# A decoder layer on eight cores: eight places for the first eight weight tiles, and orders of all engines drawn anew

**Profiler page.** The page is one execution under the profiler, slowest core; times in us unless marked ns, Lnnn a source line. Parts: engine busy times, 40 slices in busy tenths (PEclk is TensorE's granted clock), DMA queues, the critical chain, the costliest instruction groups (busy, mean ns, idle before and its releaser), DMA issues.

```text
span 409.2 us, 6986 instructions; the slowest of 8 cores (401.8 to 409.2 us)
## 1 busy us (share of the span) xinstructions
PE 375.0 (92%) x2272; PEld 194.7 (48%) x2272; DVE 308.9 (75%) x694; ACT 274.4 (67%) x582; POOL 176.4 (43%) x204
## 2 busy tenths in 40 slices
PE   2897999999999999999997869979999989999991
PEld 2343555545555465455555424221233537767650
DVE  2558858998699787776768697857884567999984
ACT  3559999888787764464936503746767886879741
POOL 8205346544435436222552410244210344869862
PEclk9999999999999999999998968977999999999997
DMA  7864666966857450355140110330000000000011
GB/s 201 254 186 142 181 128 163 167 180 157 208 127 172 143 91 17 58 102 122 28 77 2 46 31 2 91 105 25 1 2 0 2 1 2 2 1 2 2 51 51
DMA packets 43151, 33.98 MB, mean 83 GB/s; under 512 B 30312, under 2 KB 34792, under 8 KB 42988
## 3 DMA queue, kind: packets, MB, share of 16 engines
q1 hardware_dynamic: 43116, 33.54, 33.4%
HBM read 22.50 MB, written 1.05 MB: 58 GB/s over the span
## 4 chain that ended last, share of the span: by engine, by line
PE 75%; DVE 7%; ACT 7%; DMA 6%; issue 2%; SPq 1%; POOL 1%; POOLq 0%; ACTq 0%; DVEq 0%
PE bank L395 22%; PE bank L492 10%; PE bank L1431 10%; PE bank L1446 7%; PE bank L456 7%; PE bank L1138 6%; PE bank L406 3%; DMA r_stage<-in_w_kv 3%; PE bank L1104 3%; PE bank L1122 3%; PE bank L440 2%; DVE c_mx L1259 2%; DMA r_wo<-in_down_scales 2%; DVE r_w L647 1%; PE bank L1155 1%
## 5 line engine op out<-in xcount | busy, mean ns | idle before, releaser
L395 PE MATMUL bank<-r_w,r_x_parts 128*128 128x512 f16 x504 | 113.4, 379 | 1.1 <-DVE r_qk L681 1.1
L395 PEld LDWEIGHTS bank<-r_w,r_x_parts 128*128 128x128 f16 x504 | 48.9, 98 | 56.9 <-ACT r_raw L535 1.0
L1259 DVE TENSOR_REDUCE c_mx<-bank 128x1 f32<-128x512 f32 x64 | 41.6, 684 | 11.4 <-PE bank L1104 10.9
L492 PE MATMUL bank<-r_wo,r_out_t 128*128 128x512 f16 x192 | 46.7, 383 | 0.0
L1193 ACT ACTIVATE r_scores<-bank 128x512 f32<-128x512 f32 x64 | 35.6, 597 | 14.7 <-PE bank L1122 14.3
L607 POOL TENSOR_TENSOR a_rno<-a_ssq,a_neg_half 128x8 f32<-128x8 f32 x16 | 27.6, 1728 | 37.0 <-DVE a_ssq L675 36.8
L647 DVE SCALAR_TENSOR_TENSOR r_w<-r_stage,r_w 128x256 f16<-128x256 f32 x64 | 34.1, 586 | 10.7 <-ACT r_w L516 10.6
L555 ACT ACTIVATE r_scores<-bank,a_a_bias,a_a_scale 128x256 f32<-128x256 f32 x64 | 31.1, 582 | 7.7 <-PE bank L440 7.7
L1138 PE MATMUL bank<-r_scores,c_vT 128*32 128x512 f32 x128 | 34.3, 618 | 0.9 <-ACT r_scores L1193 0.8
L1142 PE MATMUL bank<-r_scores,c_ones 128*32 128x512 f32 x128 | 34.3, 618 | 0.0
L516 ACT ACTIVATE r_w<-r_stage 128x256 f16<-128x256 f32 x64 | 29.0, 518 | 7.9 <-DMA r_stage<-in_w_qg 5.5
(11 more groups left out here) (167 smaller groups left out, 750.1 us busy)
## 6 DMA issues: line engine op xcount, KB each, us to landing
r_stage<-in_w_qg SPq DMA_DIRECT2D x16, 384.0 KB, 4.5
r_stage<-in_w_kv SPq DMA_DIRECT2D x16, 384.0 KB, 5.0
r_stage<-in_w_o SPq DMA_DIRECT2D x16, 256.0 KB, 3.3
r_stacks<-r_ctx SPq DMA_DIRECT2D x48, 32.0 KB, 2.7
r_wo<-in_down_scales SPq DMA_DIRECT2D x1, 1408.0 KB, 8.4
xs<-in_x SPq DMA_DIRECT2D x2, 512.0 KB, 8.2
r_ctx<-in_ctx SPq DMA_DIRECT2D x4, 256.0 KB, 6.8
out<-r_stage SPq DMA_DIRECT2D x4, 256.0 KB, 2.0
```

The lines of the kernel that those rows point to most:

```text
L395: ins = nc.tensor.matmul(pp[t][:], xT[a][:, kt, b * T + t * P:b * T + (t + 1) * P], w[k % 2][:, c, kt, kind * 512:(kind + 1) * 512], start ...
L492: ins = nc.tensor.matmul(y[t][:], oT[:, op, h, t * P:(t + 1) * P], wo[k % 2][:, wp, h, :], start=(begins and h == 0 and n == 0), stop=(END ...
L1259: nc.vector.tensor_reduce(mx[:, u % 2, j:j + 1], score[j % 2][:], AXX, ALU.max, negate=True).then_inc(s_mx, 1)
```

**Starting point.**

- time, median of 3: 409.96 us (409.86 to 410.51)
- the profiled execution: 410.99 us, span of its slowest core 409.2 us
- spans of the eight cores: 401.8 to 409.2 us
- busy in the span: TensorE, VectorE, ScalarE, GpSimd: 375.0, 308.9, 274.4, 176.4 us
- read from HBM in the span: 22.50 MB
- one weight tile of w_qg or w_kv: 384 KB, about 4.5 to 5 us from issue to landing

**Task.**

```python
def attn(tokens, Wqg, Wkv, Wo, ls_iaw, ls_hws):      # 16 heads, DK = 64, DV = 128
    queries, gates = split(tokens @ Wqg)
    keys, values = split(tokens @ Wkv)
    queries, keys, values = l2norm(queries), l2norm(keys), l2norm(values)
    sim = einsum('bhid,bhjd->bhij', queries, keys)
    r = 1.0 / (exp(ls_iaw) + 1.0)
    attn = square(relu(1.0 - r * (1.0 - sim)))
    aggr = einsum('bhij,bhjd->bhid', attn, values)
    out = tanh_norm(aggr) * tanh(silu(gates)) * exp(ls_hws)
    return out @ Wo

x = layernorm(x + attn(x, ...))
x = layernorm(x + xattn(x, ctx, ctx, gamma))         # softmax attention over channels, 8 heads
x = layernorm(x + ffn(x, ...))                       # 4-bit weights with group scales, 1408 hidden, rms norm
```

**Modification.** The first eight weight tiles get eight places of their own: the four stage places, and four more in the regions of the values (two), of the raw queries and of the squares, which nothing has used by then. Their loads wait for nothing. Tiles 8 to 11 wait until the tile eight numbers earlier has been split, and later tiles wait for the one four numbers earlier, as before. Beside this, the lists of calls of all five engines are replaced by others. The same calls are made, apart from a few extra waits in the lists.

```diff
     STAGES = 4
     stage = mem.view("stage", [P, STAGES, HG * HC])
-    slots = [stage[:, i, :] for i in range(STAGES)]
+    opening = [mem.view(region, [P, HG * HC], at=at) for region, at in
+               (("v", 0), ("v", 4 * HG * HC), ("raw", 0), ("squares", 0))]
+    slots = [stage[:, i, :] for i in range(STAGES)] + opening
+    SLOTS = len(slots)
...
-    s_stage = [sem(f"stage_loaded{i}") for i in range(STAGES)]
+    s_stage = [sem(f"stage_loaded{i}") for i in range(SLOTS)]
...
+    def slot(n):
+
+        return n if n < SLOTS else n % STAGES
+
+    def loads(n):
+
+        return 1 if n < SLOTS else (n - SLOTS) // STAGES + 2
+
...
             kind, i, kt, m = ALL_STAGES[n]
-            after(sp, s_wlo, n - STAGES + 1)
+            if n >= SLOTS:
+                sp.wait_ge(s_wlo, n - (STAGES if n >= SLOTS + STAGES else SLOTS) + 1)
...
-            act.wait_ge(s_stage[n % STAGES], 16 * (n // STAGES + 1))
+            act.wait_ge(s_stage[slot(n)], 16 * loads(n))
...
 # sync engine
-            self_load_weights(0); self_load_x(0); self_load_ls(); self_load_weights(3); self_load_scales()
-            cross_load_gamma(); self_load_weights(2); self_load_weights(1); cross_load_ctx(1); self_load_x(1)
-            cross_load_ctx(0); self_load_weights(4); self_load_weights(5); self_load_weights(6)
+            self_load_ls(); self_load_x(0); cross_load_gamma(); self_load_x(1); self_load_weights(0)
+            self_load_weights(1); self_load_weights(4); self_load_weights(2); self_load_weights(3)
+            self_load_scales(); self_load_weights(6); self_load_weights(5); self_load_weights(7)
...
 # TensorE
-            self_transpose_x(0, 0); self_broadcast_ls(); self_transpose_scales(); self_transpose_x(0, 1)
-            self_project_slice(2, 0, 0); self_project_slice(2, 1, 0); self_project_slice(0, 0, 0)
+            self_broadcast_ls(); self_transpose_x(0, 0); self_transpose_x(0, 1); self_transpose_x(1, 0)
+            self_project_slice(2, 0, 0); self_project_slice(2, 1, 0); self_project_slice(1, 0, 0)
...
 # ScalarE
-            self_split(0); self_x_high(0, 0); self_exp_ls(); self_copy_scales(); self_x_high(0, 1)
-            self_split(1); self_split(2); self_split(3); cross_ctx_high(0); cross_ctx_high(1); self_split(4)
+            self_exp_ls(); self_x_high(0, 0); self_x_high(0, 1); self_split(0); self_split(1)
+            self_x_high(1, 0); self_split(2); self_split(3); self_split(4); self_split(5); self_split(6)
+            self_split(7); cross_ctx_high(0); cross_ctx_high(1); self_split(8); self_chunk(0, 0, 0)
...
 # VectorE
-            self_split(0); self_x_low(0, 0); self_factors(); self_x_low(0, 1); self_split(1); self_split(2)
+            self_factors(); self_x_low(0, 0); self_x_low(0, 1); self_split(0); self_split(1); self_x_low(1, 0)
```

More of the change, by code:

```diff
@@ L1597, in _ @@
[L1597 to L1601, removed]
@@ new lines, in _ @@
+            cross_scores(0, 9); cross_scores(0, 10); cross_scores(0, 11); cross_scores(0, 12)
+            self_transpose_o(7, 0, False, None); cross_scores(0, 13); cross_scores(0, 14)
+            self_transpose_o(7, 1, False, None); cross_scores(0, 15); self_project_out(7, 0, 0)
+            self_project_out(7, 1, 0); cross_scores(1, 0); cross_scores(1, 1); cross_transpose_maxima(0)
+            self_project_out(7, 1, 1); self_project_out(7, 0, 1); cross_scores(1, 2)
+            self_project_out(7, 0, 2); self_project_out(7, 0, 3); cross_scores(1, 3); cross_scores(1, 4)
@@ new lines, in _ @@
+            cross_scores_T(0, 0); cross_scores_T(0, 1); self_project_out(7, 1, 2); self_project_out(7, 1, 3)
+            cross_scores_T(0, 2); cross_scores(1, 5); cross_scores(1, 6); cross_scores_T(0, 3)
+            cross_scores_T(0, 4); cross_weigh(0, 1); cross_scores_T(0, 5); cross_scores(1, 7)
+            cross_scores(1, 8); cross_scores_T(0, 6); cross_weigh(0, 3); cross_scores_T(0, 7)
+            cross_scores_T(0, 8); cross_weigh(0, 5); cross_scores(1, 9); cross_scores_T(0, 9)
+            cross_scores_T(0, 10); cross_weigh(0, 7); cross_scores(1, 10); cross_scores(1, 11)
@@ new lines, in _ @@
+            cross_weigh(1, 9); cross_scores_T(1, 12); cross_scores(2, 14); cross_scores(2, 15)
+            cross_scores_T(1, 13); cross_weigh(1, 11); cross_scores(3, 0); cross_scores(3, 1)
+            cross_scores_T(1, 14); cross_scores_T(1, 15); cross_weigh(1, 13); cross_scores(3, 2)
+            cross_transpose_maxima(2); cross_scores(3, 3); cross_weigh(1, 15); cross_scores(3, 4)
+            cross_scores(3, 5); cross_scores_T(2, 0); cross_scores_T(2, 1); cross_scores(3, 6)
+            cross_pick_sums(1); cross_scores(3, 7); cross_scores_T(2, 2); cross_scores(3, 8)
@@ new lines, in _ @@
+            cross_scores_T(2, 3); cross_weigh(2, 1); cross_scores_T(2, 4); cross_scores(3, 9)
+            cross_weigh(2, 3); cross_scores(3, 10); cross_scores_T(2, 5); cross_scores_T(2, 6)
+            cross_spread(1); cross_scores_T(2, 7); cross_scores(3, 11); cross_scores(3, 12)
+            cross_scores_T(2, 8); cross_weigh(2, 5); cross_scores_T(2, 9); cross_scores_T(2, 10)
+            cross_scores(3, 13); cross_scores(3, 14); cross_weigh(2, 7); cross_scores_T(2, 11)
+            cross_scores_T(2, 12); cross_scores(3, 15); cross_weigh(2, 9); cross_scores_T(2, 13)
@@ new lines, in _ @@
+            cross_transpose_maxima(3); cross_scores_T(2, 14); cross_weigh(2, 11); ffn_transpose_x(0)
+            cross_scores_T(2, 15); cross_weigh(2, 13); cross_scores_T(3, 0); cross_scores_T(3, 1)
+            ffn_transpose_x(1); cross_weigh(2, 15); cross_scores_T(3, 2); cross_scores_T(3, 3)
+            cross_weigh(3, 1); ffn_group_sums(0, 0); cross_scores_T(3, 4); ffn_group_sums(0, 1)
+            cross_scores_T(3, 5); cross_pick_sums(2); cross_weigh(3, 3); ffn_group_sums(0, 2)
+            ffn_group_sums(0, 3); cross_weigh(3, 5); cross_scores_T(3, 6); ffn_group_sums(1, 0)
@@ new lines, in _ @@
+            self_split(7); cross_ctx_high(0); cross_ctx_high(1); self_split(8); self_chunk(0, 0, 0)
+            self_split(9); self_split(10); self_chunk(0, 0, 1); self_chunk(0, 1, 0); self_gates(0, 0)
+            self_gates(0, 1); self_copy_scales(); self_x_high(1, 1); self_chunk(0, 1, 1); self_split(11)
+            act.wait_ge(attention.s_ssq, 3); self_chunk(1, 0, 0); self_split(12); self_split(13)
+            act.wait_ge(attention.s_ssq, 4); self_chunk(1, 0, 1); self_split(14); self_chunk(1, 1, 0)
@@ new lines, in _ @@
+            ffn_scale_even(8, 0); ffn_scale_even(8, 1); ffn_scale_even(8, 2); ffn_bend(6)
+            ffn_scale_even(8, 3); ffn_scale_even(9, 0); ffn_scale_even(9, 1); ffn_scale_even(9, 2)
+            ffn_bend(7); ffn_hidden_high(6); ffn_hidden_high(7); ffn_scale_even(9, 3); ffn_x_high(3)
+            ffn_scale_even(10, 0); ffn_bend(8); ffn_scale_even(10, 1); ffn_scale_even(10, 2)
+            ffn_scale_even(10, 3); ffn_hidden_high(8); ffn_scale_even(11, 0); ffn_bend(9)
+            ffn_scale_even(11, 1); ffn_scale_even(11, 2); ffn_scale_even(11, 3); ffn_bend(10)
@@ L1860, in _ @@
+            ffn_scale_even(20, 2); ffn_hidden_high(16); ffn_mean_square(1); ffn_bend(17)
+            ffn_scale_even(20, 3); ffn_hidden_high(17); ffn_scale_even(21, 0); ffn_scale_even(21, 1)
+            ffn_bend(18); ffn_scale_even(21, 2); ffn_scale_even(21, 3); ffn_bend(19); ffn_hidden_high(18)
+            ffn_bend(20); ffn_hidden_high(19); ffn_bend(21); ffn_hidden_high(20); ffn_hidden_high(21)
+            ffn_mean_square(2); ffn_mean_square(3)
         @block.gpsimd
@@ L1881, in _ @@
-            self_scale_gate(4, 1); self_norm_scale(6, 0); self_norm_scale(6, 1); self_aggregate_rsqrt(5, 0)
-            pool.wait_ge(attention.s_pp, 40); ffn_constants(); self_scale_gate(5, 0)
+            pool.wait_ge(attention.s_rel, 4); self_key_factors(1); self_aggregate_rsqrt(0, 0)
+            self_aggregate_rsqrt(0, 1); self_scale_gate(0, 0); self_norm_scale(2, 0); self_norm_scale(2, 1)
+            cross_ctx_low(2); self_scale_gate(0, 1); self_key_factors(2); self_aggregate_rsqrt(1, 0)
@@ L1883, in _ @@
+            self_aggregate_rsqrt(4, 0); pool.wait_ge(attention.s_rel, 20); self_key_factors(5)
+            self_scale_gate(4, 0); self_norm_scale(6, 0); self_aggregate_rsqrt(4, 1); self_scale_gate(4, 1)
+            self_norm_scale(6, 1); pool.wait_ge(attention.s_pp, 40); ffn_constants()
+            self_aggregate_rsqrt(5, 0); self_scale_gate(5, 0)
             pool.wait_ge(attention.s_rel, 24); self_key_factors(6); self_norm_scale(7, 0)
-            self_aggregate_rsqrt(5, 1); self_scale_gate(5, 1); self_norm_scale(7, 1); self_key_factors(7)
@@ L1911, in _ @@
+            ffn_product(19); ffn_add_halves(20, 0); ffn_add_halves(20, 1); ffn_product(20)
+            ffn_add_halves(21, 0); ffn_add_halves(21, 1); ffn_product(21); ffn_inverse_deviation(1)
+            ffn_inverse_root_mean_square(2); ffn_inverse_root_mean_square(3); ffn_inverse_deviation(2)
+            ffn_inverse_deviation(3)
         @block.vector
@@ new lines, in _ @@
```

(55 more changed lines are left out.)

636 lines of the change are left out of this document (267 added, 369 removed).

**Effect.** Slower: a run takes 0.53% more time than it did.

| | before | after |
|---|---|---|
| time, median in the same session | 410.5 us | 412.9 us |
| ratio to before (95% interval) | | 1.0053 (1.0029 to 1.0076) |
| profiled execution, span of its slowest core | 410.99, 409.2 us | 412.66, 410.9 us |
| first slice of the projections starts (median of 8 cores) | 11.0 us | 14.5 us |
| last slice starts | 29.4 us | 31.2 us |

The 410.5 and the 412.9 us are medians of 11 runs each in that session. Ratios leave out runs in which the granted clock of a die was low, and in one later comparison, of four kernels, it was low on all eight cores of the chip (a mean of 0.87 to 0.92, where it is 0.96 to 0.98 here) and the kernel before took 437.2 us, so nothing is concluded from its times.

What follows compares the result with a forecast made beforehand. The first weights' projections were taken as bound first by transfers, then by TensorE. From 410.0 us, 1.0 for the opening and 0.8 for the transfer at 40 us were subtracted, giving 408.2 us, range 404.0 to 413.0 us.

Steps and rivals of the forecast that it cites:

- projections begin near 12 us: Opening: first weight tiles land behind 1 MB of x, so projections begin somewhat later, near 12 us.
- the 1 MB of x ahead of the weights: Opening: x is issued ahead of the weights; the later start gives back about 1.3 us of the projections' gain.
- then nearly without stall, 2.3 us less: First projections: 27 matmuls at 217 ns run nearly without stall, 5.9 us instead of 8.12, 2.3 us less.
- 1 us of gain: Opening: 2.3 us saved on the 27 matmuls, less about 1.3 us for the later start, leaves 1 us.
- 0.8 us for the weight transfer at 40 us: Chain at 40 us: loads running further ahead hide some of a 3.51 us weight transfer, counted as 0.8 us.
- the freed loads: Opening: loads 4 to 7 no longer wait on splits; loads running further ahead should hide some transfer time.
- The late orders, counted as zero: From 350 us: redrawn orders can move TensorE's idle 9.7 us of 60 either way by a few us; counted zero.
- strongest danger: Attention splits or evictions and last-stage downs: new orders make TensorE wait some 4 us more, giving 412.5 us; slower 0.30.

**Why the prediction missed the direction: the new head of the lists.**

The prediction was 408.2 us, faster; the changed kernel takes 412.9 us, 0.53% slower than before (ratio 1.0053, 95% 1.0029 to 1.0076). The time lies inside the range (404.0 to 413.0 us); the direction was wrong. Times of stages below are medians of the eight cores in one profiled execution of each kernel.

**The main cause is the head of the new lists.** The first unit's projections run as 24 slices of three matmuls, and three things at the start delay the first of them: the factors (scalars of the attention) come first on VectorE, both halves of x are loaded ahead of weight tile 0, and a third transpose of x comes ahead of the first slice. With only these undone (tile 0 loaded and split first, the factors and the third transpose later), and all else of the change kept, the ratio is 0.9975 (0.9937 to 1.0013). With only this head put into the kernel before, it is 1.0113 (1.0058 to 1.0169). The first slice starts at 11.0 us before, at 14.5 us after, at 11.1 us with the head repaired and at 15.0 us with the new head alone. So the head decides the sign; the clock in a later stage, below, is a second part.

**How it delays, in the profile of the kernel after.**

```profile
2.42 6.92 POOL L1239 MEMSET r_stacks<- 1x8192 f16 x1
...
3.44 5.93 DVE L777 TENSOR_SCALAR a_els<-a_els 128x16 f32<-128x16 f32 x1 [2.45 <-ACT a_els L516]
```

The first factor instruction works on 128x16 elements and takes 0.17 us wherever it starts behind the memset. Here it starts inside it and lasts until the memset is over, at 9.34 us. The low part of x(0, 0), a VectorE step that TensorE's transposes are held for, comes behind it on the same engine at 9.98 us. From there the chain runs through the transpose of x(0, 1), its high and its low part, and the transpose of x(1, 0) to the first slice at 14.50 us. The Trainium skill, "SBUF — State Buffer", section "Who interferes with whom", says that VectorE's `tensor_scalar` can enter a two-port mode in which it and a GpSimd instruction exclude each other for a whole instruction, and that the one that comes second waits in full; by that rule the trace agrees: 5.93 against 0.17 us, ending with the memset. The split of a tile that ran at 5.48 us in the kernel before, inside the memset, took 1.03 us for two instructions, against 1.04 us for two behind the memset, and was not held. With the factors moved behind the low parts and nothing else, the first slice came at 13.1 us, so 1.4 of the 3.5 us go with the held instruction; the other 2.1 us go with the loads, the third transpose and the place of the splits together, which no run separates.

**The step that failed is "projections begin near 12 us": they began at 14.5 us, and at 11.0 us before.** I counted one cause of delay, the 1 MB of x ahead of the weights, and gave back 1.3 us for it. The start moved by 3.5 us. I read neither who comes first on VectorE in the new list nor what GpSimd does at that time, though both the memset of 6.92 us (in the trace of the kernel before) and the lists were there to be read. That tile 0 would land late was right: 11.5 us instead of 4.5 us, its transfer taking 8.6 us from issue to landing where it had taken 3.8 us.

**The step "then nearly without stall, 2.3 us less" held roughly.** From the start of the first slice to that of the last it took 18.4 us before and 16.7 us after, 1.7 us less, although the pace was 253 ns for a matmul over a run of 60 on core 5 and not the 217 ns that I took from a run of 24. Start and pace together give 3.5 - 1.7 = 1.8 us of loss at the end of the slices (29.4 and 31.2 us), where I had forecast 1 us of gain.

**The step "0.8 us for the weight transfer at 40 us" came to 0.2 us.** In its own stretch the gain was larger than forecast: TensorE's idle time from 32 to 45 us was 2.8 to 3.5 us on the cores before and is 1.1 us after, about 2 us less. But it is given back: from 60 to 75 us the idle time was 0 to 0.8 us before and is 0.4 to 3.0 us after. From the first whole projection to the last it is 184.6 us before and 184.4 us after. On core 5 of the kernel after, the waits of TensorE there are

```profile
PE bank L452 <- ACT r_scores L567: 3.0, 1, 3.0
```

for ScalarE's scores, and the chain of waits has a transfer just ahead of them:

```profile
54.60 6.53 DMA r_stage<-in_w_qg
```

The tile could be loaded only when a split had freed its place, and it landed 0.9 us after ScalarE was ready to split it; ScalarE's scores stand behind that split in its list. So the wait on a weight tile is still there, only 20 us on. At the last projection the kernel is still 1.8 us behind (217.0 against 215.2 us), at the first weighing of the cross attention 0.8 us (255.7 against 254.9 us); which calls win the 1.0 us between these two was not looked at.

**The places counted as harmless, and are not.** The prediction counted the freed loads as a gain only. Put into the kernel before by themselves, they cost 0.64% (ratio 1.0064, 1.0017 to 1.0111). Between 60 and 95 us TensorE is idle for 0.6 to 2.0 us on the eight cores, where it was idle for 0 to 0.8 us before; up to 1.0 us of it on a core is a wait for the transposing transfers ahead of the out-projections, which the kernel before doesn't have there. The mechanism stays open: that the transfers of weights are in the way of these is argued from the name of the wait alone.

**The late orders, counted as zero and named as the strongest danger.** With the late part of the new lists alone the kernel before has a ratio of 1.0017 (0.9971 to 1.0063): no loss of 4 us from there, which the prediction had named as its strongest danger, and zero was within what can be measured. That danger also took in the splits of the attention stage, which no run took alone. That the time came out at 412.9 us, close to the 412.5 us named for it, is chance: the cause that the runs show is at the other end of the program. The reading behind this term was wrong as well. The 9.7 us for which TensorE is idle from 350 us on were taken for waits that an order can move, but 9.5 us of them lie behind the last down projection (0.8 us of this behind the end of the span), as two stretches of the kernel before show, core 5:

```profile
350.00:400.00 50.00, 49.85 (x346) 33.25 (x345) 46.17 (x112) 36.72 (x99) 39.54 (x54) 1.00 0.03 12
400.00:409.20 9.20, 0.49 (x3) 0.00 (x0) 4.46 (x12) 1.22 (x4) 2.91 (x6) 0.76 0.15 57
```

TensorE is busy for 49.85 of the 50 us up to 400, and from the start of the last down projection to the end of the span it is 9.1 us in both kernels. The new order moves 2.6 us within these stages. At full clock the weighing of the cross attention takes 76.6 instead of 74.0 us, the feed-forward 2.6 us less (63.3 instead of 65.9 us).

**The second part is the clock in the weighing.** At the first weighing the median core is 0.8 us later than before, at the end of its span about 4 us (408.1 against 403.8 us). In the profiled executions TensorE's granted clock falls to 0.5, its lower level of 1.2 GHz, for part of the weighing:

```profile
275.00:280.00 5.00, 5.00 (x16) 0.70 (x15) 4.25 (x6) 2.83 (x6) 3.48 (x2) 0.50 0.18 48
```

is core 5 of the kernel after, and

```profile
275.00:280.00 5.00, 4.79 (x28) 2.02 (x26) 5.00 (x9) 4.84 (x8) 2.13 (x1) 1.00 0.06 14
```

core 1 in the same execution (stretch, its us, busy us of PE, PEld, DVE, ACT and POOL, granted clock, DMA share, GB/s). The weighing's matmuls on core 5 and on core 1 of the kernel after, first and last start in us,

```profile
L1150 PE MATMUL bank<-r_scores,c_vT x128: 592/617/1063, 258.1 to 338.5; 128*32 128x512 f32 x128
...
L1150 PE MATMUL bank<-r_scores,c_vT x128: 592/593/617, 253.2 to 329.8; 128*32 128x512 f32 x128
```

take 80.4 and 76.6 us. In the 10 us before the clock fell, TensorE was busy for 8.70 us on core 5, and for as much in the same part of the work, 5 us earlier, on core 1, where it stayed at 1.00. Six of the eight cores take 80.4 to 80.5 us, about 3.9 us more than at full clock; before, three of eight took 75.3 to 78.6 us instead of 74.0. The slowest core has it in both of these executions, but not in most others of the kernel before. In all seven runs of the changed kernel that enter the ratio the slowest core has a mean granted clock of 0.959 to 0.963; in 30 such runs of the kernel before, in two later sessions, it is below 0.967 in six and 0.967 to 0.976 in the others. The changed kernel's cores with a mean below 0.97 (34 of 56) have a median span of 408.8 us, the others of 403.5 us, and the median over all cores of the kernel before is 404.9 and 405.6 us in these sessions. So the slowest core pays for the clock more often than before, and by these figures the changed kernel's cores at full clock are not slower. This is a part of the 2.4 us, of a size that no run isolates. It is not what rearranging the head took away: with the head repaired the slowest core has 0.963 to 0.967 in every run as well, and the gain is there at either clock (408.8 to 406.4 us, and 403.5 to 401.4 us). The late order alone brings the low clock to 9 of 72 cores only; what else in the lists brings it is open.

**What stays open.** If the three parts simply added (0.64% for the places, 1.13% for the head, 0.17% for the late order), the middle of the new lists would have had to gain some 1.4% to end at 0.53%. That is arithmetic on ratios with wide intervals; no run took the middle alone. Also, a first slice 3.4 us earlier (with the head repaired) makes the first whole projection only 0.7 us earlier (31.9 against 32.6 us), but the last projection 1.4 us (215.6 against 217.0 us) and the first weighing 2.2 us (253.5 against 255.7 us). The last agrees with the 2.1 to 2.4 us by which the cores' spans are shorter; why the lead shrinks and grows again is not settled. And one run did not show the gain: on a chip with a low clock, the changed kernel with the whole opening of the lists of before took 442.3 us, where the kernel before took 437.2 us. Whether that is the seam between the two sets of lists is not shown.

**What to carry to other kernels.**

When a list is reordered, write down for each engine what its first calls are and what the others run at that time, above all a long GpSimd memset: a small VectorE instruction ahead of the critical one can be held until the memset is over. Put what the first matmul needs (its weight tile, and only the part of x that it reads) first in the load queue; here this was a part of the repaired head that took the slower time away. More room for loads is no gain by itself: eight places for the opening tiles cost the kernel before 0.64%. And before idle time is counted as something that an order can win, look where it lies: here nearly all of the last stage's was behind the last matmul.

**What the runs showed of the hardware.**

- Two VectorE tensor_scalars of 128x16 float32, 0.17 us each, took 5.93 and 5.87 us inside a GpSimd memset that only writes, on one partition (1x8192 float16, 6.92 us); two scalar_tensor_tensor instructions with both inputs in SBUF took 1.03 us together inside the same memset in the kernel before. I had not expected that so small an instruction, against a memset on a single partition, is held at all.
- A load of 384 KB took 3.8 us from issue to landing as the first in the queue, and 8.6 us with 1 MB ahead of it, issued from the same engine. The Trainium skill, "DMA: Bandwidth & Descriptors", section "Two DMAs through the same engine are not ordered", says that the descriptors of one queue of one DMA engine start in order; the landings here (x first, then the tile) agree with it.
- In one execution of the same program, the clock in the same stretch was 0.50 on one core and 1.00 on another, and the weighing took 80.4 us on the one and 76.6 us on the other.
